# Moving one 128-column block of the attention transpose from TensorE to VectorE in even heads, and the adding of exponential sums from VectorE to ScalarE

**Profiler page.** The page is one execution under the profiler, slowest core; times in us unless marked ns, Lnnn a source line. Parts: engine busy times, 40 slices in busy tenths (PEclk is TensorE's granted clock), DMA queues, the critical chain, the costliest instruction groups (busy, mean ns, idle before and its releaser), DMA issues. The chain is left out here.

```text
span 4856.7 us, 140557 instructions
## 1 busy us (share of the span) xinstructions
PE 4713.8 (97%) x46594; PEld 2728.5 (56%) x46594; DVE 4586.6 (94%) x5370; ACT 3825.4 (79%) x5894; POOL 1220.7 (25%) x5135
## 2 busy tenths in 40 slices
PE   6999999999999999999897999999999999999999
PEld 3444444444444444444445666666666666666666
DVE  8999999999999999999788999999999999999998
ACT  5888866666666666666527999999999999999998
POOL 2555555555555555555300000000000000000000
PEclk8999999999999999999998999999999999999999
DMA  8555543323333243232322212321124211232120
GB/s 332 175 184 181 179 117 80 71 67 86 98 74 77 65 97 89 68 83 65 118 95 104 78 58 77 128 76 69 58 78 136 77 59 63 82 128 78 58 76 26
DMA packets 257485, 474.80 MB, mean 98 GB/s; under 512 B 52064, under 2 KB 150880, under 8 KB 232848
## 3 DMA queue, kind: packets, MB, share of 16 engines
q1 hardware_dynamic: 257424, 474.07, 32.4%
HBM read 406.42 MB, written 67.57 MB: 98 GB/s over the span
## 5 line engine op out<-in xcount | busy, mean ns | idle before, releaser
L796 ACT ACTIVATE b_z<-b_z,b_nm 128x1024 f32<-128x1024 f32 x1024 | 1168.3, 1142 | 545.2 <-POOLq L605 544.1
L747 DVE CUSTOM_DVE_ANT_0 b_z<-b_s_ps,mask 128x1024 f32<-128x1024 f32 x1024 | 1206.0, 1214 | 156.4 <-PE b_s_ps L628 155.2
L1152 ACT ACTIVATE d_z<-d_z,d_mx 128x1024 f32<-128x1024 f32 x1024 | 1176.1, 1149 | 105.8 <-DVE d_mx L1102 105.8
L1172 ACT ACTIVATE d_pt<-d_t_ps 128x1024 f32<-128x1024 f32 x1024 | 1043.6, 1019 | 32.2 <-PE d_t_ps L1019 32.2
L1019 PE MATMUL d_t_ps<-ident,d_z 128*128 128x128 f32 x8192 | 1035.6, 277 | 33.9 <-ACT d_pt L1172 26.9
L628 PE MATMUL b_s_ps<-b_k,b_q 64*32 64x512 f32 x16384 | 1019.2, 598 | 11.3 <-DMA b_q<-queries 6.8
L1019 PEld LDWEIGHTS d_t_ps<-ident,d_z 128*128 128x128 f32 x8192 | 885.2, 141 | 240.3 <-issue 174.6
L1035 PE MATMUL d_o_ps<-d_pt,v 128*64 128x256 f32 x8192 | 997.7, 385 | 0.2 <-ACT d_pt L1172 0.2
L759 DVE STREAM_TRANSPOSE b_z<-b_z 128x1536 f32<-128x1536 f32 x512 | 908.3, 1774 | 5.0 <-ACT b_z L796 5.0
L1084 DVE SCALAR_TENSOR_TENSOR d_z<-d_f_low,f,d_f_bc 128x3072 f32<-128x3072 f32 x256 | 874.2, 3415 | 1.9 <-DMA d_f_low<-f 1.9
L1102 DVE CUSTOM_DVE_ANT_0 d_z<-d_z,mask,d_mx 128x3072 f32<-128x3072 f32 x256 | 873.6, 3413 | 0.2 <-DVE d_z L1084 0.2
(11 more groups left out here) (91 smaller groups left out, 3024.0 us busy)
## 6 DMA issues: line engine op xcount, KB each, us to landing
mask<-masks SPq DMA_DIRECT2D x128, 1024.0 KB, 6.7
mask<-masks SPq DMA_DIRECT2D x384, 256.0 KB, 6.8
b_adj<-in_adj SPq DMA_DIRECT2D x32, 2048.0 KB, 9.1
masks<-mask SPq DMA_DIRECT2D x128, 256.0 KB, 4.1
b_q<-queries SPq DMA_DIRECT2D x256, 64.0 KB, 2.5
d_f_bc<-f SPq DMA_DIRECT2D x8, 2048.0 KB, 7.1
d_f_low<-f SPq DMA_DIRECT2D x8, 1536.0 KB, 10.8
b_k<-in_keys SPq DMA_DIRECT2D x8, 1024.0 KB, 5.5
```

What stands on the lines that cost most here:

```text
L747: nc.vector.tensor_tensor_reduce(out=z[:, sl, g, :], in0=s_ps[:, bank:bank + 2, :].rearrange("p b n -> p (b n)"), in1=mask[:, slot, g, :], ...
L796: nc.scalar.activation(z[:, sl, g, :], z[:, sl, g, :], ACT.Exp, bias=nm[:, sl, g:g + 1], accum_out=rs[:, sl, g:g + 1]).then_inc(s["exp"], 1)
L1152: nc.scalar.activation(zc, zc, ACT.Exp, bias=mx[:, v8, 1:2], scale=-1.0, accum_out=rs[:, v8, e:e + 1]).then_inc(s["exp"], 1)
L1172: nc.scalar.activation(pt[:, b % PT - 1:b % PT + 1, :], t_ps[:, b % 4 - 1:b % 4 + 1, :], ACT.Copy).then_inc(s["evac"], 1)
```

**Old kernel.**

| What | us or share |
|---|---|
| Median time of 3 runs (4852.15 to 4859.56) | 4856.4 |
| The profiled execution's own time | 4858.52 |
| Its span | 4856.7 |
| TensorE matmul (PE) busy in the span | 4713.8 (97%) |
| VectorE (DVE) busy | 4586.6 (94%) |
| ScalarE (ACT) busy | 3825.4 (79%) |
| GpSimd (POOL) busy | 1220.7 (25%) |
| First layer, 1300 to 1500 us: PE, DVE, ACT busy | 200.00, 184.82, 128.97 |
| First layer while masks are still made, 300 to 500 us: PE, DVE, ACT busy | 192.71, 189.96, 165.18 |
| Second layer, 4000 to 4400 us: PE, DVE, ACT busy | 395.20, 398.33, 380.06 |

**Computes.**

```python
def layer0(h, x2, v, adj):
    scores = einsum('hnd,hmd->hnm', heads(h) / 8, heads(x2))
    attn = softmax(where(adj > 0, scores, NEG_FILL), axis=-1)
    return einsum('hnm,hmd->hnd', attn, heads(v))

def layer1(h, adj, W, a):
    h = einsum('nf,kfp->knp', h, W)                  # 8 heads of 64
    e = leaky_relu(f2[:, :, None] + f1[:, None, :], 0.2)   # f1, f2: dot products of h with a
    att = softmax(where(adj > 0, e, NEG_INF), axis=-1)
    return einsum('knm,kmp->knp', att, h)

x = x + layer0(relu(layernorm(x)), x2, v, adj)
x = x + layer1(relu(layernorm(x)), adj, W, a)
```

**Patch.** In even heads of the first layer VectorE transposes 896 of the 1024 columns of a quarter instead of 768. TensorE then has one block of 128 to transpose there instead of two, and ScalarE one block to copy out. Odd heads stay as they were. The 16 weighing steps of a unit keep their number, but in even heads 14 of them read what VectorE transposed and 2 what TensorE did (12 and 4 before). So in TensorE's order an even unit has 12 + 2 steps and an odd one 14 + 4. In the second layer VectorE no longer adds up the four partial sums of each row; ScalarE does it with two small activations for each unit, set right after its copy of the output.

```diff
-FLIP = 768
+FLIPS = (896, 768)
...
-    JN = (QTR - FLIP) // P
+    JN = 2
+    blocks = lambda sl: (QTR - FLIPS[sl]) // P
+    flip_steps = lambda sl: FLIPS[sl] // 64
...                                            # TensorE: turn(u, du, jb)
+                if jb >= blocks(sl):
+                    return
...
-                mm.then_inc(s["turned"], 1)
+                mm.then_inc(s["turned"], JN // blocks(sl))
...                                            # TensorE: body(u)
+                own, other = flip_steps(u.j), flip_steps(1 - u.j)
                 for r in range(4):
                     scores(u, 2 * r)
                     scores(u, 2 * r + 1)
                     if r == 0:
-                        for n in range(FLIP_STEPS, FLIP_STEPS + 2):
+                        for n in range(own, own + 2):
                             weigh(u, -2, n)
                     if r == 1:
-                        for n in range(FLIP_STEPS + 2, STEPS):
+                        for n in range(own + 2, STEPS):
                             weigh(u, -2, n)
                         turn(u, -1, 0)
                         total(u, -1)
                     if r == 2:
                         turn(u, -1, 1)
-                        for n in range(FLIP_STEPS // 2):
+                        for n in range(other // 2):
                             weigh(u, -1, n)
                     if r == 3:
                         turn_out(u, -2)
-                        for n in range(FLIP_STEPS // 2, FLIP_STEPS):
+                        for n in range(other // 2, other):
                             weigh(u, -1, n)
...                                            # VectorE: flip(u, du, g)
-                both = z[:, sl, g:g + 2, 0:FLIP]
+                both = z[:, sl, g:g + 2, 0:FLIPS[sl]]
                 nc.vector.transpose(both, both).then_inc(s["flipped"], 2)
...                                            # second layer, VectorE: add_up(u)
-                dve.wait_ge(s["exp"], u.at(8, 0))
-                nc.vector.tensor_reduce(rsum[:, h2, :], rs[:, v8:v8 + 2, :], AX.X, ALU.add).then_inc(s["sums"], 1)
-                dve.wait_ge(s["sums"], u.at(2, -1))
+                dve.wait_ge(s["summed"], u.at(2, 0))
                 nc.vector.reciprocal(rinv[:, h2, :], rsum[:, h2, :]).then_inc(s["sums"], 1)
...                                            # second layer, ScalarE
+            def add_sums(u):
+                if not u.exists(-1):
+                    return
+                h2 = (u.j - 1) % 2
+                act.wait_ge(s["exp"], u.at(8, 0))
+                if u.exists(-3):
+                    act.wait_ge(s["added"], u.at(1, -2))
+                for sub in range(SUB):
+                    four = rs[:, (2 * u.j - 2) % 8 + sub, :]
+                    nc.scalar.activation(four, four, ACT.Copy, accum_out=rsum[:, h2, sub:sub + 1])\
+                        .then_inc(s["summed"], 1)
...
                     if b == 5:
                         copy_o(u)
+                        add_sums(u)
```

More of the change, by code:

```diff
@@ L356, in attend0 @@
     G8 = 8
-    JN = (QTR - FLIP) // P
-    NB = FLIP // 32
-    STEPS, FLIP_STEPS = BLK, NB // 2
+    JN = 2
+    blocks = lambda sl: (QTR - FLIPS[sl]) // P
+    flip_steps = lambda sl: FLIPS[sl] // 64
+    STEPS = BLK
     W = UNITS
@@ L643, in turn @@
                 for g in range(G8):
-                    mm = pe.transpose(t_ps[:, g * P:(g + 1) * P], z[:, sl, g, FLIP + P * jb:FLIP + P * jb + P], ident[0][:])
-                mm.then_inc(s["turned"], 1)
+                    mm = pe.transpose(t_ps[:, g * P:(g + 1) * P], z[:, sl, g, QTR - P * (blocks(sl) - jb):][:, 0:P],
+                                      ident[0][:])
+                mm.then_inc(s["turned"], JN // blocks(sl))
             def total(u, du):
@@ L670, in weigh @@
                         pe.wait_ge(s["added"], u.at(1, du - 1))
-                if n >= FLIP_STEPS and (n - FLIP_STEPS) % 2 == 0:
-                    pe.wait_ge(s["evac"], u.at(JN, JN * du + (n - FLIP_STEPS) // 2 + 1))
+                rest = n - flip_steps(sl)
+                if rest >= 0 and rest % 2 == 0:
+                    pe.wait_ge(s["evac"], u.at(JN, JN * du + (rest // 2 + 1) * JN // blocks(sl)))
                 for e in range(2):
-                    if n < FLIP_STEPS:
+                    if rest < 0:
                         b = 2 * n + e
@@ L677, in weigh @@
                     else:
-                        jb, i = divmod(2 * (n - FLIP_STEPS) + e, 4)
-                        b = NB + JN * i + jb
+                        jb, i = divmod(2 * rest + e, 4)
+                        b = FLIPS[sl] // 32 + blocks(sl) * i + jb
                         moving = pt[:, jb, :].rearrange("p (g i r) -> p g i r", g=G8, i=4)[:, :, i, :]
@@ L742, in masked @@
                     if u.exists(-2):
-                        dve.wait_ge(s["pv"], u.at(STEPS, -2 * STEPS + FLIP_STEPS))
+                        dve.wait_ge(s["pv"], u.at(STEPS, -2 * STEPS + flip_steps(sl)))
                         dve.wait_ge(s["turned"], u.at(JN, -JN))
@@ L801, in copy_out @@
                     return
-                act.wait_ge(s["turned"], u.at(JN, jb + 1 - JN))
+                done = JN // blocks(1 - u.j % 2)
+                if jb >= blocks(1 - u.j % 2):
+                    return
+                act.wait_ge(s["turned"], u.at(JN, (jb + 1) * done - JN))
                 if u.exists(-2):
-                    act.wait_ge(s["pv"], u.at(STEPS, -2 * STEPS + FLIP_STEPS + 2 * jb + 2))
-                nc.scalar.activation(pt[:, jb, :], t_ps[:], ACT.Copy).then_inc(s["evac"], 1)
+                    act.wait_ge(s["pv"], u.at(STEPS, -2 * STEPS + min(flip_steps(u.j % 2) + 2 * jb + 2, STEPS)))
+                nc.scalar.activation(pt[:, jb, :], t_ps[:], ACT.Copy).then_inc(s["evac"], done)
             def copy_o(u):
@@ L880, in attend1 @@
         s = {n: sem("d_" + n) for n in (
-            "masked", "exp", "leaky", "turned", "evac", "pv", "o_copied", "o_turned", "added", "sums", "filled",
+            "masked", "exp", "leaky", "turned", "evac", "pv", "o_copied", "o_turned", "added", "sums", "summed", "filled",
             "made16", "passed_dve")}
@@ L1109, in add_up @@
                 h2 = (u.j - 1) % 2
-                v8 = (2 * u.j - 2) % 8
                 parity = ((u.j - 1) % 4) // 2
-                dve.wait_ge(s["exp"], u.at(8, 0))
-                nc.vector.tensor_reduce(rsum[:, h2, :], rs[:, v8:v8 + 2, :], AX.X, ALU.add).then_inc(s["sums"], 1)
-                dve.wait_ge(s["sums"], u.at(2, -1))
+                dve.wait_ge(s["summed"], u.at(2, 0))
                 nc.vector.reciprocal(rinv[:, h2, :], rsum[:, h2, :]).then_inc(s["sums"], 1)
-                dve.wait_ge(s["sums"], u.at(2, 0))
+                dve.wait_ge(s["sums"], u.at(1, 0))
                 dve.wait_ge(res_in[parity], u.loop * 4 + 16 * ((u.j - 1) // 4 + 1))
@@ L1266 @@
     v = np.asarray(L0_gnn_v).reshape(4, QTR, H, DH).transpose(2, 0, 1, 3)
-    flipped = v[:, :, :FLIP].reshape(H, 4, FLIP // 32, 32, DH).transpose(0, 1, 3, 2, 4).reshape(H, P, FLIP // 32, DH)
-    others = v[:, :, FLIP:].reshape(H, 4, (QTR - FLIP) // P, P, DH).transpose(0, 3, 1, 2, 4).reshape(H, P, -1, DH)
-    values = np.concatenate([flipped, others], axis=2)
+    values = np.empty((H, P, CH, DH), v.dtype)
+    for h, head in enumerate(v):
+        flip = FLIPS[h % 2]
+        values[h, :, :flip // 32] = head[:, :flip].reshape(4, flip // 32, 32, DH).transpose(0, 2, 1, 3)\
+            .reshape(P, flip // 32, DH)
+        values[h, :, flip // 32:] = head[:, flip:].reshape(4, -1, P, DH).transpose(2, 0, 1, 3).reshape(P, -1, DH)
     given = {"x": x, "adj": adj_rows, "keys": keys, "values": values, "w": L1_gnn_W, "a": L1_gnn_a}
```

**Predicted.** The prediction took TensorE to bound the first layer after mask making, and VectorE never to wait in the second. It summed 4856 - 14 (units without mask making) + 3 (mask-making units) - 13 (second layer) = 4832 us, between 4800 and 4858.

**After the run.** The kernel needs nearly the same time, 0.24% more.

The changed kernel takes 4867.7 us (median of 11 runs, 4864.08 to 4869.23) against 4854.87 us for the kernel before (11 runs). The ratio is 1.0024, with an interval from 1.0016 to 1.0033. So it became slower by 0.24%, where 4832 us had been forecast.

The account below looks back on a forecast made before the run.

Parts of the forecast that it names:

- 35.9 us for a pair could become 34.9: First layer after mask making: an even head loses one TensorE transpose block, 1.1 us, shortening a pair by up to 1.0 us.
- Inside its 2.6 us of waiting: First layer: VectorE's transposes grow 0.3 us each, 1.2 us a pair, and fit in its 2.6 us of waiting.
- Odd units carry two steps more: First layer: two weighing steps (1.0 us) leave even units' second round and odd units carry two more; no separate cost given.
- The wait for the last exponential: First layer, even units' second round: TensorE's transpose after the removed steps would wait some 0.8 us for the last exponential.
- The mask-making units: First 32 units: VectorE has about 0.8 us of slack for 0.6 us more work; 3 us added.
- The second layer's half: Second layer: VectorE loses at most 0.18 us a unit, ScalarE gains about 0.5; gain taken as 0.10 a unit, 13 us.

**Why the prediction was wrong, and where it was right.**

The forecast was 4832 us; the kernel took 4867.7, slower where faster had been given 0.71. The chance for slower was 0.10, and the range ended at 4858.

**The main cause is a chain through VectorE and TensorE in odd units of the first layer.** There TensorE's weighing of the even head cannot start before VectorE has transposed the last group. In the changed kernel that transpose is over at about 1527.1 us, TensorE has finished its scores at about 1526.4, and it stands still for 0.82 us. Then it has all 14 weighing steps to do before the next unit's scores, for which VectorE waits 0.67 and 1.00 us. The odd unit grew from 17.96 to 18.83 us. In the even unit two steps were gone, but TensorE waits 0.53 us for VectorE's mask, and the unit fell only from 17.96 to 17.83. So a pair of units grew from 35.92 to 36.66 us, and the first layer ended 33.7 us later. Experiments took the 0.74 us apart (the units are read from the trace of each kernel; those of the last two rows also have the second layer changed, which alone left the pair at 35.93):

| Kernel | Even unit, us | Odd unit, us | Pair, us | Step |
|---|---|---|---|---|
| before | 17.96 | 17.96 | 35.92 | |
| TensorE's second block of even heads left out, nothing else | 18.16 | 17.43 | 35.59 | -0.33 |
| with two weighing steps moved from the second round of even units to the last two rounds of odd ones, and ScalarE's second copy gone, VectorE's transposes still at 768 columns | 17.84 | 18.29 | 36.13 | +0.54 |
| VectorE's transposes at 896 columns too: the change | 17.83 | 18.83 | 36.66 | +0.53 |

**"35.9 us for a pair could become 34.9": this step failed.** The busy shares seemed to say that TensorE was the limit, with no idle time at all and VectorE waiting 1.3 us a unit. But leaving the 1.02 us block out of the kernel before, with nothing added anywhere, took only 0.33 us from a pair (4838.38 us against 4855.21). The block had stood in time in which the weighing would have waited for VectorE's transpose: without it 0.42 us of that wait came to light in the odd unit, and the even unit grew by 0.20. TensorE without idle time had a second limit close behind it.

**"Inside its 2.6 us of waiting": wrong as well.** VectorE's 1.2 us more for a pair were set against its idle time in the whole pair. That idle time lies before the masks of the first and the fourth round, behind TensorE. Two of the four longer transposes, 0.27 us each, stand in the first two rounds of the odd unit, with no idle time of VectorE between them and the weighing steps that wait for the result. With all transposes back at 768 columns and the rest of the change kept, the pair lost 0.53 us, just the length of these two, and the kernel took 4841.97 us.

**"Odd units carry two steps more" was named, but priced at nothing.** It was taken as moved work. On the chain it is added work: the steps came to a place where VectorE waits for what follows, and cost the odd unit 0.86 us there, all of their length. They left a place where they ran while VectorE masked, and of their 1.0 us the even unit gave back only 0.32. (ScalarE's second copy went in the same step; what it does alone was not tried.) Leaving two of the 14 out took 0.87 us from the pair (4831.13 us).

**The wait for the last exponential was the wrong one.** The prediction gave 0.8 us for it in even units. Most of what the two steps leave behind there was indeed lost, but to another wait, for VectorE's mask; that the size fits is luck. There was no wait of TensorE for the exponential in the steady part of the changed kernel. With the maxima 0.3 us earlier in each round the pair stayed at 36.67 us and the two waits of TensorE as they were. The mechanism exists: TensorE waited 0.38 us for that exponential when VectorE's transposes were short, and 0.62 us with two weighing steps less. In both kernels the even unit took 17.84 us, against 17.83 in the changed one, so this limit lies just behind the mask's.

**The mask-making units were a small miss.** 3 us more were given for them. The first fourteen pairs took 37.28 us on average before and 37.15 after, 1.8 us less in all.

**The second layer's half was right in kind and too small.** 13 us were forecast from 0.10 us a unit. The half alone gained 22 us (4835.74 against 4858.07), and the unit fell from 17.73 to 17.53 us. VectorE was the limit there (busy 399.22 us of 400), and a little more came through than the 0.18 us of reduction and handover that the prediction had called the most. The doubt was whether ScalarE could take the work; its two activations cost 0.37 us a unit (4006.08 to 4006.45 us), below the 0.5 assumed, and stand right before a wait that was 0.67 us long and is now almost gone. The Trainium skill, ScalarE: Activation LUTs, section What ACT_TABLE_LOAD costs, gives an ACTIVATE with immediate scale and bias 186 ns and 0.833 ns for each element. An estimate from that page for 4 elements is 189 ns; the trace has 221 ns for each, and the measurement decides. The Trainium skill, VectorE: DVE Perf Modes, section Rules for kernel authors, says of a reduction on the hot path that one should consider restructuring; this trace agrees, with 0.20 us gained a unit.

The sum with the right terms would have been 4854.9 + 35.5 - 1.8 - 25.6 = 4863 us (48 pairs at +0.74, the fourteen pairs with masks, 128 units at -0.20), against 4867.7 measured. The terms are read from single profiled executions, whose spans lie 7.0 us apart where the medians lie 12.8 apart, so the rest is probably the scatter of such executions; no run shows it.

**What to carry to other kernels.**

When two engines hand work to each other in a fixed order, an engine without idle time is not proof that less work on it is worth its length: find the instruction that follows the removed one, list all its waits, and see how long before each was met. Idle time of the engine that gets the work counts only in the rounds in which the work is added and before the point at which the other waits for it. Steps that move within a fixed order have a price of their own, even if their number stays the same: here the two steps cost their whole length where they came and gave back a third of it where they left.

**What the runs showed that was not expected.**

Two pieces agree with the trace to 0.01 us: the 0.53 us of the longer transposes are 2 x 0.27 us, and the 0.87 us that two steps less gave are 2 x 0.43, the room that one more step takes in a round. The even unit has a length of its own: 17.84, 17.83 and 17.84 us in three kernels, whether TensorE waits in it for the mask, for the exponential or for both. And TensorE and VectorE both wait in one stretch, TensorE 7.6 us in 200 where it had none and VectorE 13.1 us (15.2 before), with no third engine in the path: shortening GpSimd's chain by a tenth changed nothing in the pair, though ScalarE's exponentials wait for it 248.5 us in 800.
